# Where the transposes of the probabilities stand in the issue order of a fused attention and feed-forward kernel

**Trace summary.** The page is one execution under the profiler, slowest core; times in us unless marked ns, Lnnn a source line. Parts: engine busy times, 40 slices in busy tenths (PEclk is TensorE's granted clock), DMA queues, the critical chain, the costliest instruction groups (busy, mean ns, idle before and its releaser), DMA issues.

```text
span 752.4 us, 12104 instructions
## 1 busy us (share of the span) xinstructions
PE 712.3 (95%) x3769; PEld 507.5 (67%) x3769; DVE 511.2 (68%) x1201; ACT 481.4 (64%) x1068; POOL 396.2 (53%) x336
## 2 busy tenths in 40 slices
PE   7868899999999999999999999999999999998796
PEld 3546567676767777776767676767677777664675
DVE  1547467676767686767677676767686867778565
ACT  1355658576776767585858585767767675755434
POOL 1055647475656565556657474647465665503461
PEclk9898899999999999999999999999999999999999
DMA  8316523333342424242423233343424232521002
GB/s 303 90 37 198 134 73 82 106 89 111 76 123 67 119 68 133 56 133 56 114 78 86 94 89 106 88 112 72 128 65 120 70 98 57 169 76 45 1 1 112
DMA packets 53312, 72.17 MB, mean 96 GB/s; under 512 B 11008, under 2 KB 36480, under 8 KB 52992
## 3 DMA queue, kind: packets, MB, share of 16 engines
q1 hardware_dynamic: 53248, 71.39, 33.8%
HBM read 35.83 MB, written 2.23 MB: 51 GB/s over the span
## 4 chain that ended last, share of the span: by engine, by line
PE 74%; DVE 10%; issue 6%; ACT 5%; DMA 2%; SPq 1%; POOL 1%; ACTq 0%; DVEq 0%; POOLq 0%
PE bank_ps L588 17%; PE bank_ps L564 9%; PE bank_ps L579 8%; PE bank_ps L568 7%; PE bank_ps L566 7%; PE bank_ps L611 4%; PE bank_ps L613 3%; PE bank_ps L612 3%; DVE bank_ps L1145 2%; PE bank_ps L597 2%; DVE y L1192 2%; PE bank_ps L529 2%; ACT raw L829 2%; ACT probs_sb L878 1%; PE bank_ps L707 1%
## 5 line engine op out<-in xcount | busy, mean ns | idle before, releaser
L1145 DVE CUSTOM_DVE_ANT_0 bank_ps<-bank_ps,maskrow 128x128 f32<-128x128 f32 (+7 forms) x256 | 195.3, 763 | 165.0 <-PE bank_ps L568 163.6
L1028 POOL TENSOR_TENSOR swp<-swp,cos_sin 64x512 f32<-64x512 f32 x62 | 79.3, 1278 | 152.6 <-DMA swp<-raw 150.4
L878 ACT ACTIVATE probs_sb<-bank_ps,low_col 128x128 f32<-128x128 f32 (+2 forms) x192 | 122.1, 636 | 36.6 <-DVE low_col L1145 30.9
L878 ACT ACTIVATE far_sb<-bank_ps,low_col 128x1024 f32<-128x1024 f32 (+1 forms) x64 | 68.0, 1062 | 116.3 <-DVE low_col L1145 110.3
L588 PE MATMUL bank_ps<-turned,values 128*64 128x512 f32 (+3 forms) x768 | 141.1, 496 | 0.1
L564 PE MATMUL bank_ps<-key_hi,q_hi 128*128 128x512 f32 (+4 forms) x384 | 122.4, 373 | 13.0 <-DMA key_lo<-key_lo 7.7
L564 PEld LDWEIGHTS bank_ps<-key_hi,q_hi 128*128 128x128 f32 x384 | 68.8, 190 | 77.0 <-issue 49.7
L1039 POOL TENSOR_TENSOR q_lo<-raw,q_hi 128x512 fp32r<-128x512 f32 x62 | 78.9, 1283 | 68.6 <-ACT q_hi L834 67.1
L566 PE MATMUL bank_ps<-key_lo,q_hi 128*128 128x512 f32 (+4 forms) x384 | 112.0, 346 | 0.0
L568 PE MATMUL bank_ps<-key_hi,q_lo 128*128 128x512 f32 (+4 forms) x384 | 111.7, 345 | 0.0
L579 PE MATMUL bank_ps<-id,probs_sb 128*128 128x128 f32 x672 | 106.5, 275 | 1.2 <-ACT turned L860 0.9
(11 more groups left out here) (157 smaller groups left out, 1087.1 us busy)
## 6 DMA issues: line engine op xcount, KB each, us to landing
turned<-far_sb SPq DMA_DIRECT2D x192, 64.0 KB, 2.0
turned<-far_sb SPq DMA_DIRECT2D x192, 56.0 KB, 2.0
qw_sb<-in_qw SPq DMA_DIRECT2D x16, 576.0 KB, 4.8
ow_sb<-in_ow SPq DMA_DIRECT2D x16, 576.0 KB, 6.7
swp<-raw SPq DMA_DIRECT2D x128, 64.0 KB, 2.4
att<-inv_rows SPq DMA_DIRECT2D x64, 128.0 KB, 2.8
y<-in_x SPq DMA_DIRECT2D x1, 2048.0 KB, 10.5
out<-turned SPq DMA_DIRECT2D x8, 256.0 KB, 2.0
```

The lines of the kernel that those rows point to most:

```text
L878: act.activation(o, scores, ACT.Exp, scale=-1.0, bias=low_col[:, u:u + 1], accum_out=sum_col[:, u // 8, column(u):column(u) + 1]).then_inc ...
L1028: pool.tensor_tensor(swp[rows, c, :], swp[rows, c, :], cos_sin[rows, 1, cols], ALU.mult).then_inc(rope_set, 1)
L1145: dve.tensor_tensor_reduce(out=o, in0=o, in1=by_piece(maskrow[:, S - width(u):], u), scale=-SCALE, scalar=BIG, op0=ALU.add, op1=ALU.min, a ...
```

**Timings so far.**

| What | Value |
|---|---|
| Median of three runs | 753.29 us |
| Profiled execution, its own time | 754.22 us |
| Its span in the trace | 752.4 us |
| TensorE busy | 712.3 us (95%) |
| VectorE, ScalarE, GpSimd busy | 511.2, 481.4, 396.2 us |
| Mean granted TensorE clock of the profiled execution | 0.983 |
| Line 579, transposes | 672 entries, 106.5 us |
| Line 860, ScalarE copy of a turned tile of 128x512 (and smaller) | mean 518 ns |
| Line 829, ScalarE copy of a query tile of 128x512, one at 412.58 us | 0.60 us |
| TensorE share of the chain that ended last | 74% |

**Task.**

```python
scores = jnp.einsum('bhsr,btr->bhst', q_lat, c_kv) + jnp.einsum('bhsd,btd->bhst', q_rope, k_rope[:, 0])
scores = scores / jnp.sqrt(jnp.float32(DN + DR))
scores = jnp.where(causal, scores, jnp.finfo(scores.dtype).min)
probs = jax.nn.softmax(scores, axis=-1)
out_lat = jnp.einsum('bhst,btr->bhsr', probs, c_kv)
out = jnp.einsum('bhsr,hdr->bhsd', out_lat, wuv)
out = out.transpose(0, 2, 1, 3).reshape(b, s, H * DV)
return out @ w_out
...
x = _layernorm(x + _L0_attn_ref(x, ...), axis=-1)
x = _layernorm(x + _L0_ffn_ref(x, ...), axis=-1)
```

**Patch.** Even slots issue scores, other work, turned blocks; odd slots issue turned blocks, scores, other work. So the turned blocks of slots 0 and 1, of 2 and 3, and so on stand next to each other on TensorE. The ring order and the order of the copies on VectorE and ScalarE follow. On VectorE the subtractions that belong to "m" (`latent_weights`) now stand ahead of the mask of slot 3, and in even slots the copy of a turned block stands behind the slot's extra work.

```diff
@@ def slot_jobs(g, u):
-    names = [f"t{unit}_{c}" for c in range(pieces(unit))] if pair >= 0 and not far(unit) else []
+    turned = [f"t{unit}_{c}" for c in range(pieces(unit))] if pair >= 0 and not far(unit) else []
+    names = []
...
-    return names
+    return turned + names if u % 2 else names + turned
@@ TensorE
-                    score(g, u)
-                    turn(g, u)
-                    filler(g, u)
+                    if u % 2 == 0:
+                        score(g, u)
+                        filler(g, u)
+                        turn(g, u)
+                    else:
+                        turn(g, u)
+                        score(g, u)
+                        filler(g, u)
@@ ScalarE
-                    put_down(g, u)
-                    exponentials(g, u)
+                    if u % 2 == 0:
+                        exponentials(g, u)
+                        put_down(g, u)
+                    else:
+                        put_down(g, u)
+                        exponentials(g, u)
                     extra(g, u)
@@ VectorE
-                    mask_unit(g, u)
                     if u == 3 and g + 1 < PAIRS:
                         latent_weights(g + 1, g)
-                    put_down(g, u)
+                    if u % 2:
+                        put_down(g, u)
+                    mask_unit(g, u)
                     extra(g, u)
+                    if u % 2 == 0:
+                        put_down(g, u)
```

**After the run.** New time over old: 1.0414, so slower.

The changed kernel takes 785.19 us (median of four, 781.36 to 786.01), against 753.26 us for the kernel before: a ratio of 1.0414, 95% interval 1.0373 to 1.0456, or 31.9 us more. The forecast of slower came true; the size, 765 us with a range from 756 to 771, did not.

What follows compares the result with a forecast made beforehand. TensorE was taken to bound the kernel, busy 712.3 of 752.4 us. Terms summing to +1.1 us, taken as 0.85 in 14 to 15 pairs, gave +12 us: 765 us, between 756 and 771.

Steps and rivals of the forecast that it cites:

- No work is removed, and going from fp32 transposes to fp32r products costs nothing: TensorE, read from slot 6 at 1.72 us: such changes cost nothing today, and fewer save next to nothing.
- "n" waits about 1.0 us for the bank of "m": Slots 2 and 3: TensorE ready at 409.4, m's last subtraction ends about 410.4; wait about 1.0 us, at least 0.6.
- The second query waits about 0.3 us for the bank of the first: Slot 5: the first query's ScalarE copy of about 0.5 us stands behind a copy of t2; about 0.3 us.
- Slots 0 and 1 lose about 0.1 us: Slots 0 and 1: their four turned tiles need three banks; 0.1 us.
- Slot 14 gives back 0.3 us: Slot 14: TensorE idles around its transposes today; with the outputs first about 0.3 us comes back.
- The sum of 1.1 us was cut to 0.85: Per pair of heads: +1.1 us at most places, taken as 0.85 for unseen slack, in 14 to 15 pairs.
- the four terms: Per pair: "n" 1.0 us, second query 0.3, slots 0 and 1 0.1, less 0.3 back in slot 14.
- The list of waits was taken as complete: TensorE: added waits counted only at "n", slot 5's second query and the turned tiles of slots 0 and 1.
- Moving the mask of slot 3 behind m's subtractions: VectorE, slot 3: with this and t0's copy ahead of m, the last subtraction ends at about 410.4 against 410.50.

Runs made afterwards that it cites:

- main waits removed: Changed kernel with "n" on t0's bank, slot 5's second query on t2's, slot 8 put back, mask of slot 3 ahead of m's subtractions: 756.84 us, 1.0055 times before.
- three waits removed: Changed kernel with "n" on t0's bank, slot 5's second query on t2's, slot 8 put back on TensorE; without the mask moved: 775.13 us, 1.027 times before.

**Why the prediction was right in direction and wrong in size.**

The main cause of the 31.9 us is the pair of slots 2 and 3. The new job order puts "n" (the fused output weights) into the PSUM bank of "m" (the fused query weights), and TensorE comes to it before ScalarE and VectorE have copied "m" out. With these two slots alone put back on all engines, the kernel took 765.13 us in place of 785.19. In the old order, with nothing changed but that bank, it took 769.83 us in place of about 752, with a wait of 1.2 us in each of 13 pairs and 1.7 us in one more, 17.5 us together.

- *No work is removed, and going from fp32 transposes to fp32r products costs nothing, so the grouping gains next to nothing.* Right. Slots 6 and 7 took 3.45 us before and 3.42 after with one such change less. With the main waits removed but most blocks still grouped the kernel took 756.84 us, 1.0055 times before. The attention and "n" run in 128*64 tiles, the rest in 128*128. The Trainium skill, page "TensorEngine Tiling (Array Packing)", section "Key Properties", says that changing the tiling mode drains TensorE. No run here tests that, as TensorE changes between the two tile shapes 12 times in a pair before and after.
- *"n" waits about 1.0 us for the bank of "m".* Right: slots 2 and 3 grew by 1.16 us. The step was right in its parts too. VectorE's last subtraction for "m" was put at 3.05 us after the scores of slot 2, and it ended at 3.03 in all but three pairs; TensorE was put there at 2.05, and was. What was left out is the 0.15 us that passes from the end of the subtraction to the first product of "n". ScalarE's second copy of "m" now ends 2.31 us after those scores, where it had been 2.14, since the copy of t0 (the turned block of slot 2), which used to run ahead of the exponentials of slot 2, now stands between them and "m". The mask behind the subtractions makes up for it: they end 3.16 us after the scores before, 3.22 where that mask stands ahead of them again, and 3.03 in the changed kernel.
- *The second query waits about 0.3 us for the bank of the first.* Right: 0.32 us. With the mask of slot 3 ahead of the subtractions, slots 4 and 5 took 4.39 us while the second query still had the first one's bank, and 4.07 with another bank. The two kernels also differ in slots 2, 3 and 8, so this is a comparison and not the one wait taken away alone. In the changed kernel's trace the query starts 0.05 us after ScalarE's copy of the first ends.
- *Slots 0 and 1 lose about 0.1 us.* The place was right, the size too small: 0.28 us. This was not put back alone, so the cause rests on the trace: the tenth transpose of the two slots starts 0.05 us after ScalarE's copy of the first tile ends, 0.41 us after the ninth, where transposes otherwise start 0.11 us apart.
- *Slot 14 gives back 0.3 us.* Right: slots 14 and 15 took 0.25 us less.
- *The sum of 1.1 us was cut to 0.85 for slack that could not be seen.* This step failed. In the kernel before, TensorE was busy for 593 of the 600 us between 100 and 700 us, so there was next to no slack: the four terms measured 1.16 + 0.32 + 0.28 - 0.25 = 1.5 us.
- *The list of waits was taken as complete.* This is the larger failure: two waits were counted at nothing. The change also moved slot 8's attention ahead of its transposes, and there it waits for ScalarE's last copy of a far block. (Far blocks are those that VectorE and transfers turn.) That was 0.44 us in a pair; with slot 8 alone put back it went, and the kernel took 777.18 us. In the kernel before, that copy ended at 419.13 us and the product started at 419.65. Issued before the 0.43 us of transposes it would have had 0.1 us to spare (an estimate from these two times), and the same change delayed the copy, relative to the scores of slot 8, from 1.40 to 1.73 us; from its end to the first product another 0.25 us passed. The second wait is that of t3, the turned block of slot 5, for the bank of "n". VectorE's subtraction of "n" ends 2.01 us after the scores of slot 4 in both kernels; t3 started at 2.54 us before, and now it stands earlier, and starts at 2.16. This is the rest of the growth of slots 4 and 5 from 3.92 to 4.40 us, 0.16 us, and it rests on the trace alone.
- *Moving the mask of slot 3 behind m's subtractions was counted as a help to the bank of "m".* It is, by 0.19 us, but that is half of the matter: it also delays the exponentials, the rounding of "n" and the bank that t3 wants. With the bank of "n" exchanged alone, 1.06 us went from slots 2 and 3 and 0.63 came back in slots 4 and 5. With the mask ahead again, and three waits removed, slots 4 and 5 fell from 5.03 to 4.07 us. In the changed kernel as it stands this delay costs little, as slots 4 and 5 took 4.40 us with the mask behind, and 4.39 with it ahead and slots 2 and 3 put back; by these times the wait of "n" covers it.

Together 1.5 + 0.44 + 0.16 is 2.1 us in a pair, where 0.85 was forecast. Over pairs 2 to 14 the profiles differ by 27.7 us. From the first scores of the last pair to the end they differ by another 3.4 us, which no run takes apart. With the main waits removed a pair is still 0.25 us longer than before. The traces put that down to 0.28 us in slots 0 and 1 (the tenth transpose), 0.10 in 2 and 3 ("n" starts 0.15 us after ScalarE's copy of t0) and 0.15 in 4 and 5 (t3), less 0.25 in 14 and 15 and 0.04 in 6 and 7; no run took these away one by one.

**What to carry to other kernels.**

Where tiles pass through a small ring of banks in issue order, a new order is a new set of reuse distances: write out for each job which tile held its bank, who copies that one out and behind what, and compare with the time at which the matrix engine arrives. Go through the waits of every job that moved forward, those on other engines' data as well as those on banks. On an engine with no idle time each new wait counts in full, and a wait taken away alone may come back at the next job if the chain behind it, here a mask behind two subtractions, is still late.

**What the runs showed of the hardware that was not expected.**

Little of the chip itself. Going between fp32 transposes and other products was free to within a few hundredths of a us: with 14 such changes in a pair in place of 24, the pair's length came out as the waits alone make it. What was not expected is how exactly the parts add up: in eight kernels each stretch of slots outside an edit, slots 4 and 5 behind it aside, kept its median length within 0.05 us, at a mean granted clock of 0.983 to 0.990. Whole kernels repeat less well, as their first pair took from 44.9 to 50.7 us.
